# The last expert of the last batch on VectorE, its output in two stores, and the order of two copies of x2

## The edit

For the last batch alone, the last expert is weighted and added by VectorE, which reads Y and writes res[2] tile by tile and then takes the statistics; ScalarE and GpSimd have no part in that expert any more. The last batch's output goes out in two stores of two token tiles each, the first as soon as two tiles are normalised. In all four batches VectorE computes x2L without waiting for the plain copy x2c, and ScalarE makes that copy after x2L.

```diff
@@ sync
-            store(NB - 1)
-            sp.wait_ge(stored, 16 * NB)
+            for t in range(0, NT, 2):
+                reach(sp, "norm2", NB - 1, t + 2)
+                sp.dma_start(out[:, NB - 1, t:t + 2, :], res[2][:, t:t + 2, :]).then_inc(stored, 16)
+            sp.wait_ge(stored, 16 * (NB + 1))
@@ scalar
                 act.activation(x2H[:, :], F[0][:, :], ACT.Copy).then_inc(done["x2h"], 1)
+                reach(act, "x2l", m, 1)
                 act.copy(x2c[:, :], F[0][:, :]).then_inc(done["x2c_r"], 1)
...
                 unit(NB - 1, u)
-            experts_end(NB - 1)
@@ vector
+            def last_expert(b):
+                reach(dve, "w2d", b, U)
+                reach(dve, "yadd", b, E - 1)
+                for t in range(NT):
+                    dve.scalar_tensor_tensor(res[2][:, t, :], Y[:, t * D:(t + 1) * D], lg[:, 5, t, E - 1:E],
+                                             res[2][:, t, :], ALU.mult, ALU.add).then_inc(last_sum, 1)
+                for t in range(NT):
+                    dve.wait_ge(last_sum, t + 1)
+                    dve.bn_stats(bst[:, 2, t, :], res[2][:, t, :]).then_inc(done["stat2"], 1)
+                for t in range(NT):
+                    reach(dve, "stat2", b, t + 1)
+                    dve.bn_aggr(mv[:, 2, t, :], bst[:, 2, t, :]).then_inc(done["mv2"], 1)
...
                 reach(dve, "x2h", b, 1)
-                reach(dve, "x2c_r", b, 1)
                 dve.tensor_tensor(x2L[:, :], F[0][:, :], f32(x2H[:, :]), ALU.subtract).then_inc(done["x2l"], 1)
...
                 unit(NB - 1, u)
-            statistics(2, NB - 1)
+            last_expert(NB - 1)
             normalise(2, NB - 1, res[2])
@@ gpsimd
                 unit(NB - 1, u)
-            experts_end(NB - 1)
+            expert_add(NB - 1, E - 2)
+            deviation(2, NB - 1)
```

More of the change, by code:

```diff
@@ L192, in decoder_kernel @@
             "ld_x0", "ld_x", "ld_tok", "ld_late", "ld_ctx", "ld_w", "ld_c", "ld_moe"))
-        c_low, stored = sem("c_low"), sem("stored")
+        c_low, stored, last_sum = sem("c_low"), sem("stored"), sem("last_sum")
         su = {n: sem(f"su_{n}") for n in (
```

## What the kernel has to compute

```python
def _L0_ffn_ref(x, router_w, w1, v1, w2):
    ...
    logits = xf @ router_w.T
    probs = jax.nn.softmax(logits.astype(jnp.float32), axis=-1)
    top_w, top_e = jax.lax.top_k(probs, TOP_K)
    ...
    c = jnp.sum(jax.nn.one_hot(top_e, NUM_EXPERTS, dtype=x.dtype) * top_w[..., None], axis=1)
    out = jnp.zeros_like(xf)
    for e in range(NUM_EXPERTS):
        h = jax.nn.silu(xf @ w1[e].T) * (xf @ v1[e].T)
        out = out + h @ w2[e] * c[:, e:e + 1]
    return out.reshape(B, S, H)
...
x = _layernorm(x + _L0_ffn_ref(x, ...), axis=-1)
```

## The kernel as it stood

| what | value |
|---|---|
| time, median of 3 runs (lowest to highest) | 429.75 us (429.61 to 431.14) |
| the profiled execution's own time | 430.36 us |
| its span | 428.6 us |
| TensorE matmuls busy | 357.5 us (83% of the span) |
| VectorE busy | 287.1 us (67%) |
| ScalarE busy | 200.4 us (47%) |
| GpSimd busy | 105.1 us (25%) |
| a store of a batch (256 KB), from issue to landing | 2.5 us (median of 4) |
| mean granted clock of TensorE | 0.892 of full speed |

### Its profile

One profiled execution on the slowest core, in us unless ns is written; L12 is line 12 of the kernel. 1 busy time (PEld: TensorE's weight loads), 2 busy tenths in 40 slices (PEclk: granted clock), 3 DMA queues, 4 the chain that ended last, 5 costly groups with the idle time before them and its releaser, 6 DMA issues.

```text
span 428.6 us, 6449 instructions
## 1 busy us (share of the span) xinstructions
PE 357.5 (83%) x1988; PEld 270.0 (63%) x1988; DVE 287.1 (67%) x678; ACT 200.4 (47%) x466; POOL 105.1 (25%) x125
## 2 busy tenths in 40 slices
PE   4676887994998999976989999859989998399981
PEld 3566753453887777345877775448877772278871
DVE  3867585598688952788988653986979523565652
ACT  4758124773136355792155567751263554024441
POOL 6130440117013212235041213170132122102223
PEclk9858667997699999996999999987999999659996
DMA  8700000000000000100000000100000000000000
GB/s 277 307 2 1 24 0 0 2 12 3 0 2 2 2 0 2 43 19 0 0 0 0 0 0 0 61 0 0 0 0 0 0 0 24 1 2 0 2 0 24
DMA packets 3880, 8.69 MB, mean 20 GB/s; under 512 B 715, under 2 KB 1432, under 8 KB 3480
## 3 DMA queue, kind: packets, MB, share of 16 engines
q1 hardware_dynamic: 3864, 8.49, 5.6%
HBM read 6.92 MB, written 1.05 MB: 19 GB/s over the span
## 4 chain that ended last, share of the span: by engine, by line
PE 47%; DVE 29%; issue 9%; ACT 6%; POOL 4%; DMA 1%; DVEq 1%; POOLq 0%; ACTq 0%; SPq 0%
PE moe_y L388 9%; DVE smax L1146 6%; PE moe L372 5%; PE moe L376 5%; PE moe L373 5%; DVE res L1018 3%; DVE rsum L1173 2%; DVE acc L1023 2%; PE front L467 2%; PE front L477 2%; PE front L468 2%; DVE stage L991 2%; PE front L536 2%; POOL rstd L1328 2%; DVE bst L1009 2%
## 5 line engine op out<-in xcount | busy, mean ns | idle before, releaser
L1306 POOL TENSOR_TENSOR res<-stage,res 128x512 f32<-128x512 f32 x32 | 41.0, 1281 | 136.6 <-ACT stage L698 136.6
L704 ACT ACTIVATE stage<-moe 128x512 f32<-128x512 f32 x64 | 38.5, 602 | 73.8 <-PE moe L376 72.0
L388 PEld LDWEIGHTS moe_y<-w2s,stage 128*128 128x128 f32 x512 | 65.4, 191 | 11.8 <-ACT stage L698 7.5
L991 DVE SCALAR_TENSOR_TENSOR stage<-stage,moe 128x512 f32<-128x512 f32 x64 | 43.8, 684 | 41.9 <-ACT stage L704 41.7
L388 PE MATMUL moe_y<-w2s,stage 128*128 128x128 f32 x512 | 68.0, 277 | 1.9 <-ACT stage L698 1.9
L372 PE MATMUL moe<-x2H,w1H 128*128 128x512 f32 x128 | 57.3, 447 | 0.8 <-ACT x2H L719 0.7
L698 ACT ACTIVATE stage<-moe_y,lg 128x128 f32<-128x128 f32 x128 | 36.6, 368 | 42.4 <-PE moe_y L388 32.6
L373 PE MATMUL moe<-x2H,w1L 128*128 128x512 f32 x128 | 53.5, 418 | 0.0
L376 PE MATMUL moe<-x2L,w1H 128*128 128x512 f32 x128 | 53.4, 417 | 0.1
L996 DVE TENSOR_TENSOR stage<-stage,moe 128x512 f32<-128x512 f32 x64 | 44.0, 688 | 9.2 <-DVE stage L991 6.9
L741 ACT ACTIVATE pr<-front 77x512 f32<-77x512 f32 x64 | 34.9, 594 | 12.9 <-PE front L468 12.7
(11 more groups left out here) (200 smaller groups left out, 614.4 us busy)
## 6 DMA issues: line engine op xcount, KB each, us to landing
stage<-w SPq DMA_DIRECT2D x1, 1024.0 KB, 6.1
stage<-v SPq DMA_DIRECT2D x1, 1024.0 KB, 8.1
w2s<-w SPq DMA_DIRECT2D x1, 1024.0 KB, 10.1
xt<-x_tok SPq DMA_DIRECT2D x4, 256.0 KB, 3.1
out<-res SPq DMA_DIRECT2D x4, 256.0 KB, 2.5
xf<-x_feat SPq DMA_DIRECT2D x1, 768.0 KB, 5.8
pr<-xs SPq DMA_DIRECT2D x4, 128.0 KB, 2.2
gz<-w_in SPq DMA_DIRECT2D x1, 321.0 KB, 2.9
```

The source lines that it names most:

```text
L388: mm = pe.matmul(Y[:, t * D:(t + 1) * D], mt_h[:, u % 3, t * P:(t + 1) * P], w2s[:, u, :], start=(u % FC == 0 and t == 0), stop=(u % FC == ...
L704: act.activation(mt_u[:, u % 2, :], M[2 * u % 3][:, :], ACT.Tanh).then_inc(done["tanh_m"], 1)
L991: dve.scalar_tensor_tensor(mt_u[:, u % 2, :], mt_u[:, u % 2, :], 1.0, a[:, :], ALU.add, ALU.mult).then_inc(done["moe_u"], 1)
L1306: pool.tensor_tensor(res[2][:, :, :], ye[:, e % 2, :].rearrange("p (t d) -> p t d", t=NT), res[1 if e == 0 else 2][:, :, :], ALU.add).then ...
```

## Timing with the edit

New time over old: 0.9952, so close to no change.

The changed kernel took 428.32 us (median of 12 runs, 426.58 to 430.22) beside 429.86 us for the kernel before (12 runs, 428.98 to 432.36). The ratio is 0.9952 with a 95% interval of 0.9929 to 0.9975, so about 0.5% faster, or 2.06 us by the ratio; by the interval 1.1 to 3.1 us. The ratios here are not quotients of the two medians beside them: these medians lie 1.54 us apart, and the means of the same runs 2.05 us. The profiled execution took 427.01 us, its span is 425.2 us, 3.4 us less than that of the kernel before. The busy times are VectorE 287.5 us, ScalarE 199.1 us, GpSimd 103.6 us, and TensorE 353.8 us, 3.7 us less than before; of these, 3.46 us lie ahead of the last batch's experts.

A forecast was written before the change was run, and what follows sets the result against it. The last batch's expert stage, with TensorE busy until 419.24 us and then a serial tail, was taken to set the end. Gains 1.45 + 0.25 + 0.4 - 0.1 = 2.0 us gave 427.75 us; predicted 427.7 us, range 427.0 to 428.6.

The forecast's parts named there:

- the line of 0.5%: Whole kernel: faster by over 0.5% (below 427.6 us) had chance 0.46, within 0.5% 0.51, slower 0.03.
- the step on the last expert: Tail after TensorE's last matmuls: four VectorE operations take 1.10 us plus 0.04 us handover; statistics start 1.45 us earlier.
- the term for the two stores: Last batch's output: the last store moves half the bytes, saving an estimated 0.25 us, between 0 and 0.45 us.
- the term for the order of the copies: Last batch's x2 matmuls: x2's low part starts about 0.5 us earlier, winning 0.4 us, down to 0.2 us.
- The condition that the prediction named: Last batch's x2 matmuls: if TensorE's clock rises no earlier, the gain of 0.4 us falls to 0.2 us.
- The step on the loop: Loop's three rounds: VectorE's mask products leave nothing to win; the later copy may hold the router's matmuls 0.1 us once.
- The rival: All four batches: the order of the x2 copies carries most of the gain; expert alone stays above 0.998; no chance given.

## Afterwards

### Why the prediction was right

The measured ratio of 0.9952 (0.9929 to 0.9975) is a gain of 2.06 us; the prediction was a gain of 2.0 us, 427.7 us with a range of 427.0 to 428.6 us, and the median was 428.32 us. The median lies near the upper end of the range. The prediction stood close to the line of 0.5% and gave both sides nearly the same chance; the middle of the ratio came out just inside 0.5%. That the sum came so close is in part luck: the step on the last expert held, but the term for the two stores was too small and the term for the order of the copies too large by nearly the same amount.

**The main cause is the tail behind TensorE's last matmuls.** Before, ScalarE weighted the last expert (four operations, 1.14 us), GpSimd added it (1.26 us), and only then did VectorE take the statistics for the layer norm, 2.62 us after TensorE. Now VectorE weights and adds the expert itself, straight from the PSUM bank, and the statistics start 1.08 us after TensorE: 1.54 us less, of about 2.2 us that the stretches of the traces give for the whole change. With this part of the change alone it was 1.09 us and the ratio 0.9954 (0.9930 to 0.9977); with this part alone undone it was 2.62 us again and the ratio 0.9976 (0.9956 to 0.9995). The two ratios add up to more than the whole change (0.46% and 0.24% beside 0.48%), which their intervals allow; so the sizes here are read from the traces. Runs at the same mean granted clock show both parts more sharply: at 0.900 the kernel before took 428.68 to 429.31 us (4 runs), and at 0.901 the kernel with only the last expert moved took 426.92 to 427.43 us (3 runs) and the one with only that part undone 428.06 and 428.36 us.

**The step on the expert held.** The prediction took 1.10 us for the four operations from another row of the trace with four operations of the same kind, and 0.04 us for the handover, a gain of 1.45 us. Measured: 1.12 us, and the statistics start 1.04 us after the first of them, a little before the record of the last one ends. The four pieces of 128 columns cost more than one piece of 512: VectorE's operation of the same kind over 128x512 elements, also with one operand from a bank and one from SBUF, takes 0.684 us in the experts' units. The Trainium skill, "VectorE: DVE Perf Modes", section "The TRN2 errata — SBUF-src ops pay a fixed extra latency per instruction", says that an operation that reads SBUF pays a fixed cost per instruction, so that many small tiles pay it once per tile. This trace agrees: 4 x 128 columns in 1.12 us, 1 x 512 in 0.684 us.

**The term of the stores was too small.** The prediction counted 0.25 us as an estimate between 0 and 0.45 us for the two stores; it is about 0.5 us, above that range. With the stores alone changed, 2.37 us pass from the end of the normalising to the end of the span, where the kernel before has 2.93 us, and in the changed kernel 2.41 us. The rows behind it: a store of 256 KB lands 2.5 us after its issue, one of 128 KB 1.9 us after it, and the first half is already under way while VectorE still normalises the other. The Trainium skill, "DMA: Bandwidth & Descriptors", section "Anatomy of one DMA — SWDGE (gpsimd) path", puts a transfer that GpSimd issues at about 2.0 us fixed plus its bytes over 436 GB/s; by that, an estimate, half the bytes would save 0.3 us. The trace has 0.6 us between the two sizes, on the queue of SyncE, and the measurement decides.

**The term of the order of the copies was too large.** In the last batch's first unit (six matmuls of x2 with two weight matrices) the third matmul needs x2L, the low part of x2, and so had waited for the plain copy. The prediction said that it would now follow without a gap and its successor start 0.4 us earlier, and that 0.2 us would be left if the clock rose no earlier; its sum took the 0.4 us. The first half held: the successor started 3.24 us behind the transposes of x2 instead of 3.67 us. But of these 0.43 us only 0.34 us are left at the last expert in this pair of traces, and about 0.2 us in the mean of three traces with the old order (44.15 us) against three with the new one (43.94 us). With the order alone changed the ratio was 0.9989 (0.9967 to 1.0012). The condition that the prediction named came true, as the chain of waits shows (start us, us, piece) where the spacing of the matmuls changes, the kernel before first and then the changed one:

```profile
383.64 0.43 PE moe L372
384.07 0.32 PE moe L373
384.39 0.23 PE moe L376
```

```profile
382.67 0.43 PE moe L375
383.09 0.26 PE moe L378
...
384.24 0.24 PE moe L374
```

A matmul takes 0.43 us until about 384.2 us in the one and 383.1 us in the other, and then 0.23 us. The granted clock is 0.50, the level of 1.2 GHz, from 375 to 383 us of the kernel before, and 1.00, the level of 2.4 GHz, from 386 to 404 us. Counted from the transposes the rise comes at about 11.3 and 11.2 us: nearly as late as before, although the work in front of it starts 0.43 us sooner. So the work that was won is now done ahead of the rise at 1.2 GHz, where in the kernel before it fell behind the rise and took about half as long: about half of the 0.43 us is left. Right behind the rise it is so in all six traces: the first product with w2 there starts 11.51, 11.40 and 11.45 us behind the transposes with the old order, and 11.22, 11.23 and 11.24 us with the new one.

**The step on the loop held.** The prediction said that the rounds of the loop over batches would win nothing and lose at most 0.1 us, in one of them. In each, VectorE is busy with the mask products when x2H, the rounded part of x2, is ready, so x2L starts less than 0.1 us sooner, and the plain copy, which the router's matmuls need, comes 1.3 us later. From the start of the rounding to x2H to the router's matmuls it was 2.64, 2.43 and 2.64 us before, and 2.54, 2.64 and 2.64 us after. The short one is the round that has the higher clock; there TensorE was through with the matmuls ahead at 106.92 us in the changed kernel and began the router's at 106.99 us, 0.14 us behind the copy's end, where before they followed without a gap. That the copy holds them is read from this order, since the trace names no releaser. The whole rounds with the higher clock (0.97) took 90.08 and 90.14 us in the two traces with the old order that have one, and 90.14, 90.24 and 90.17 us with the new one: the loss is at most about 0.1 us. Those rounds, the kernel before and then the changed one:

```profile
197.66 0.60 ACT L719 ACTIVATE x2H<-front 128x512 fp32r<-128x512 f32 x1 [4.59 <-PE front L412]
198.15 0.58 ACT L720 COPY rsum<-front 128x512 f32<-128x512 f32 x1
...
200.09 1.06 PE L395 MATMUL moe_y<-wr,rsum 128*128 128x8 f32 x8
```

```profile
104.45 0.60 ACT L721 ACTIVATE x2H<-front 128x512 fp32r<-128x512 f32 x1 [4.59 <-PE front L414]
...
106.27 0.58 ACT L723 COPY rsum<-front 128x512 f32<-128x512 f32 x1 [1.22 <-DVE x2L L1202]
...
106.99 1.03 PE L397 MATMUL moe_y<-wr,rsum 128*128 128x8 f32 x8
```

**What was left out of the sum.** The two traces differ by 3.4 us of span, of which 0.98 us lie ahead of the last batch's experts. Nothing in the runs puts that part down to the change. Two kernels whose instructions there are those of the kernel before reached that point at 374.35 us (only the last expert moved) and at 371.89 us (only the stores split), where the kernel before has 372.95 us. The granted clock of that stretch is 0.89 in the first and 0.90 in the other two; in the kernel before the round from 196.50 to 286.58 us had the higher clock (0.97, 90.08 us long), in the changed one the round from 103.30 to 193.44 us (0.97, 90.14 us), and the other full round took 93.59 us at 0.92 and 92.26 us at 0.94:

```profile
196.50:286.58 90.08, 80.41 (x482) 60.55 (x482) 66.90 (x153) 46.68 (x112) 23.05 (x28) 0.97 0.02 7
```

```profile
103.30:193.44 90.14, 80.41 (x483) 60.51 (x483) 66.83 (x153) 46.73 (x112) 22.99 (x28) 0.97 0.03 8
```

Why the higher clock falls in one round or the other stays open. So a pair of traces must be compared by stretches, and the sum of the change is 1.54 + 0.5 + 0.2 us, about 2.2 us, in the interval of the ratio.

The rival, that the copies and the rounds of the loop carry the gain, fell: with the expert alone moved and the old order of the copies the ratio was 0.9954, the whole interval below 0.998, and with the order of the copies alone changed the three rounds together took 270.05 us beside 270.04 us.

### What to carry to other kernels

In this kernel's tail nothing overlapped the weighting, the add and the statistics, so each engine that the last result passed through counted in full: look for the chain behind the last matmul and let one engine that is idle there, and that needs the result anyway, do the whole step, even with four short operations in place of one long one. Work that was won ahead of the rise of TensorE's clock was worth about half of what the timeline showed there (0.2 of 0.43 us); read it again at the end of the stage. For a gain of half a per cent compare stretches of several traces, since the part that the change doesn't touch moved by 2.5 us from trace to trace here.

### What the runs showed of the hardware

The prediction did not expect it: a store of 128 KB landed 1.9 us after its issue and one of 256 KB 2.5 us after it, so that here half the bytes were worth 0.6 us. And the round of the loop in which TensorE had the higher clock differed from execution to execution, with rounds of the same instructions between 90.1 us (granted clock 0.97) and 93.6 us (0.92).
